# First layer of a two-layer macaron block: outputs seven slots behind instead of eight, contexts split three and one, low parts of the contexts moved up in VectorE's slot

### What does this kernel compute?

```python
def ffn(x, q_w, k_w, v_w, o_w, sel_v_w, sel_o_w, rs):     # H = 8 heads, E = 8 experts, D = P = 128, S = 512
    gate_v, gate_o = top-2-of-8 sigmoid gates of x, per head, times rs      # [B, S, H, E]
    xv  = einsum('bsd,hedp->bshep', x, v_w)
    v   = einsum('bshep,bshe->bhsp', xv, gate_v)
    att = softmax(q @ k.T * SCALE)
    ctx = einsum('bhqk,bhkp->bqhp', att, v)
    out = einsum('bshep,hepd->bsd', ctx[:, :, :, None, :] * gate_o[..., None], o_w)
    return out

x = x + 0.5 * ffn(layernorm(x), ...)      # "first layer", where the change acts
x = x + attention(layernorm(x), ...)      # 16 heads of 8
x = x + 0.5 * ffn(layernorm(x), ...)      # "second layer"
```

### Which lines change?

The outputs of a tile are made seven slots behind its scores instead of eight, so a head's first output tile falls into `k = 3` of the next head instead of `k = 0` of the one after it. TensorE makes three quarters of a context in `k = 1` and the last in `k = 2`, instead of two and two. VectorE takes the context's low part first in its slot `k = 3`, ahead of the outputs, the row maximum and the values. GpSimd makes the output side of the gates in slot 5 instead of 6.

```diff
-V_AHEAD, O_BEHIND, O_BEHIND_2 = 3, 8, 6
+V_AHEAD, O_BEHIND, O_BEHIND_2 = 3, 7, 6
 FIRST_SLOTS = range(-V_AHEAD, FULL + O_BEHIND + 1)
...
-FIRST_CONTEXT = ((), (0, 1), (2, 3), ())
+FIRST_CONTEXT = ((), (0, 1, 2), (3,), ())
...
-OUTPUT_WEIGHTS_SLOT = 6
+OUTPUT_WEIGHTS_SLOT = 5
...
                 if t == -1:
                     query(0)
                     split_early_values(0)
+                if k == 3 and 1 <= g <= H:
+                    context(g - 1)
                 if 0 <= t - O_BEHIND - 1 < FULL - 1:
                     outputs(t - O_BEHIND - 1)
...
                 if t + V_AHEAD < FULL:
                     values(t + V_AHEAD)
-                if k == 3 and 1 <= g <= H:
-                    context(g - 1)
                 if 0 <= t - 1 < FULL:
                     pt_rest(t - 1)
...
-                if k == (QT - 1 if g == 1 else 1) and 1 <= g <= H:
+                if k == (2 if g == 1 else 1) and 1 <= g <= H:
                     output_gates(g - 1)
```

### Where does the old version spend its time?

How to read it: one execution, slowest core, us unless ns; L and a number is a source line. 1 busy time by engine, 2 the same in 40 slices (tenths; PEclk the granted TensorE clock), 3 DMA queues, 4 the chain that set the end, 5 groups by cost and what they waited for, 6 DMA issues and landing times.

```text
span 370.5 us, 6985 instructions; the slowest of 8 cores (368.2 to 370.5 us)
## 1 busy us (share of the span) xinstructions
PE 353.2 (95%) x1935; PEld 276.6 (75%) x1935; DVE 294.9 (80%) x856; ACT 290.6 (78%) x855; POOL 234.9 (63%) x421
## 2 busy tenths in 40 slices
PE   5989899999999999999998999999889999999997
PEld 5857677878888888786666777766478888888886
DVE  3789968787889787769968988858897787787775
ACT  3658898989999998977678766775768888888874
POOL 1065679999999999996818101010257777887784
PEclk9989999999999999999999999999999999999999
DMA  5767235554453429644512231140003053525330
GB/s 133 200 195 220 85 87 152 190 175 167 138 204 124 162 85 256 217 169 184 162 73 72 59 73 43 34 140 0 2 3 113 2 227 129 217 110 230 114 116 14
DMA packets 27961, 46.99 MB, mean 127 GB/s; under 512 B 2065, under 2 KB 22930, under 8 KB 23826
## 3 DMA queue, kind: packets, MB, share of 16 engines
q1 hardware_dynamic: 27778, 46.54, 38.8%
q10 hardware_dynamic: 144, 0.00, 0.0%
HBM read 26.81 MB, written 16.91 MB: 118 GB/s over the span
## 4 chain that ended last, share of the span: by engine, by line
PE 74%; DVE 16%; ACT 5%; issue 3%; DMA 1%; POOL 1%; SPq 0%; DVEq 0%; ACTq 0%; POOLq 0%
PE bank L578 15%; PE bank L580 14%; PE bank L579 14%; PE bank L655 5%; PE bank L874 4%; PE bank L860 4%; PE bank L839 4%; DVE vt L1527 3%; PE bank L670 3%; PE bank L669 3%; PE bank L668 3%; DVE mmax L1615 2%; DVE ot L1543 2%; DMA selraw<-in_L_ffn_sel_o_w 1%; ACT vt L1096 1%
## 5 line engine op out<-in xcount | busy, mean ns | idle before, releaser
L1527 DVE SCALAR_TENSOR_TENSOR vt<-bank,gate,vt 128x128 f32<-128x128 f32 x256 | 72.2, 343 | 28.4 <-ACT vt L1096 27.6
L1096 ACT ACTIVATE vt<-bank,gate 128x128 f32<-128x128 f32 x256 | 73.3, 383 | 8.4 <-PE bank L580 4.4
L1801 POOL TENSOR_TENSOR vt<-vt 128x256 f32<-128x256 f32 x64 | 47.9, 748 | 46.5 <-DVE vt L1527 46.5
L1129 ACT ACTIVATE ot<-bank,gn 128x128 f32<-128x128 f32 x192 | 55.3, 383 | 8.5 <-PE bank L580 6.9
L1543 DVE SCALAR_TENSOR_TENSOR ot<-bank,gn,ot 128x128 f32<-128x128 f32 x180 | 50.3, 342 | 5.1 <-ACT ot L1129 5.1
L1615 DVE TENSOR_REDUCE mmax<-bank 128x1 f32<-128x512 f32 x64 | 41.0, 685 | 6.1 <-PE bank L839 5.9
L578 PE MATMUL bank<-wv,xhl 128*128 128x512 f32 x108 | 44.2, 409 | 1.4 <-ACT vt L1096 0.6
L1204 ACT ACTIVATE pm<-bank 128x512 f32<-128x512 f32 x64 | 34.1, 609 | 14.0 <-PE bank L860 14.0
L1575 DVE TENSOR_TENSOR pt<-bank,pt 128x512 fp32r<-128x512 f32 x48 | 33.0, 687 | 14.0 <-ACT pt L1117 13.7
L580 PE MATMUL bank<-wv,xhl 128*128 128x512 f32 x108 | 43.0, 398 | 0.0
L579 PE MATMUL bank<-wv,xhl 128*128 128x512 f32 x108 | 42.7, 395 | 0.0
(11 more groups left out here) (220 smaller groups left out, 861.5 us busy)
## 6 DMA issues: line engine op xcount, KB each, us to landing
wv_split<-wv SPq DMA_DIRECT2D x8, 1024.0 KB, 5.3
wo_split<-wo SPq DMA_DIRECT2D x8, 1024.0 KB, 7.7
wo<-wo_split SPq DMA_DIRECT2D x8, 1024.0 KB, 5.8
wv<-wv_split SPq DMA_DIRECT2D x6, 1024.0 KB, 8.6
rawv<-in_L_ffn_v_w SPq DMA_DIRECT2D x8, 512.0 KB, 6.4
rawo<-in_L_ffn_o_w SPq DMA_DIRECT2D x8, 512.0 KB, 9.0
wv_third<-wv_split SPq DMA_DIRECT2D x2, 1024.0 KB, 6.6
alone_k<-qk SPq DMA_DIRECT2D x28, 64.0 KB, 2.0
```

Source lines behind the costliest of these rows:

```text
L1096: last = activation(vt[:, w % 2, e * P:(e + 1) * P], o[:, e * P:(e + 1) * P], ACT.Copy, scale=gate[:, f, k, h * E + e:h * E + e + 1])
L1129: last = activation(ot[:, u % 3, e * D:(e + 1) * D], o[:, e * D:(e + 1) * D], ACT.Copy, scale=gn[:, j % 2, k, e:e + 1])
L1527: last = v.scalar_tensor_tensor(o, p[:, e * P:(e + 1) * P], gate[:, f, k, h * E + G + e:h * E + G + e + 1], o, ALU.mult, ALU.add)
L1801: own.then(g_.tensor_tensor(a[:, 0:2 * P], a[:, 0:2 * P], a[:, 2 * P:4 * P], ALU.add)._wait_ge(v_dve, w + 1))
```

### What were the times without the change?

| | before |
|---|---|
| time, median of 3 runs | 371.1 us (371.06 to 371.15) |
| the profiled execution's own time | 372.08 us |
| its span | 370.5 us |
| spans of the eight cores | 368.2 to 370.5 us |
| TensorE busy | 353.2 us, 95% |
| VectorE busy | 294.9 us, 80% |
| ScalarE busy | 290.6 us, 78% |
| GpSimd busy | 234.9 us, 63% |

### What was predicted before the run?

The prediction took TensorE and GpSimd together to set the pace in the first layer's steady slots. It summed 2.9 us late, less 1.4, less 0.7, plus 0.4 to about +1.2 us: 372.3 us, range 369.7 to 374.6.

### Did it help?

The kernel now needs 3.2% more time.

The changed kernel takes 383.0 us (median of four runs, 382.49 to 385.21) against 371.1 us before; the ratio is 1.0324, with a 95% interval of 1.0279 to 1.0369. It is slower by 11.9 us. The profiled execution's span is 381.7 us, against 370.5.

What follows compares the result with a forecast made beforehand.

Steps and rivals of the forecast that it cites:

- TensorE and GpSimd set the pace together: First layer's steady slots: TensorE has no idle time, GpSimd is busy 38.1 of 40 us; both set the pace.
- TensorE is 2.9 us late once, for the last head's weights: Last low output weights from GpSimd: ready at 166.8 behind one more fold, TensorE's place 163.87, so 2.9 us late.
- The stalls for the context hide behind GpSimd's: Each head's first outputs: waits for the context's low part, a few tenths at most, are covered by GpSimd's stalls.
- The few tenths: Each head's first outputs: low context ready at 130.2 at the earliest, outputs issued at 130.11; a few tenths at most.
- The 0.4 us put down once for the context in the drain: Drain after the last scores: the context's chain adds 0.4 us, once.
- Less 1.4 us, since the drain is one tile shorter: Drain after the last scores: one output tile, six matmuls, already done earlier, saving about 1.4 us of TensorE.
- Less 0.7 us, since GpSimd makes the gates in slot 5: GpSimd's queue: making the gates in slot 5, where it waits 0.69 us, gets 0.7 us back.
- The strongest way to the other side, 369.7 us,: GpSimd's backlog does not bind, drain shorter by 1.4 us: 369.7 us; chance of faster by over 0.2% was 0.28.

### Why was the prediction wrong?

Forecast was 372.3 us, 1.2 us slower, with a range up to 374.6; measured was 383.0, 11.9 us slower. The direction was right, and so was the suspect, GpSimd's low output weights; the size missed by ten times. The mechanism was right for one wait only, and the count of the waits was wrong.

The main cause: with outputs seven slots behind, the first outputs of each of the eight heads come up before two subtractions that they read have ended, the low part of the output weights (GpSimd's for all heads but the last) and VectorE's low part of the context. TensorE, which had no idle time in the steady part of this stage, loses 10.9 us at these eight places (2.61, 1.00, 0.81, 0.87, 0.98, 1.47, 1.58 and 1.58 us) where it lost 0.8 before. The low weights come last at heads 0 and 2 to 5 (6.7 us), the low context at heads 1, 6 and 7 (4.2 us). With the outputs back at eight slots and all else as changed the kernel took 376.5 us, ratio 1.0109 against 1.0324: the one number is worth 8.0 us with the rest of the change in place. With both waits relaxed to the high parts at seven slots it took 375.9 us, ratio 1.0091.

Point by point:

- *TensorE and GpSimd set the pace together.* Half right. GpSimd's queue is full, busy for 37.8 of 40 us here too, and this is why the weights come late. But with TensorE's wait for the low weights alone taken away, and all of GpSimd's work left in, no idle time of over 0.12 us was left at heads 2 to 5 and 6.3 us came back (ratio 1.0153). Over these eight heads the queue hurts through this wait, not by its length.
- *TensorE is 2.9 us late once, for the last head's weights.* This is the step that failed. The wait was worked out at one head, the last whose weights GpSimd makes (head 6), and counted once, as if GpSimd's lateness were a debt paid a single time. The runs showed a wait for the weights at five heads instead, 0, 2, 3, 4 and 5, 6.7 us in all. At head 6 itself they ended at 173.57, 0.5 us behind TensorE's place (172.84 + 0.23) and not 2.9, and the wait there was for the context. The trace of before already had the reason. The outputs one slot ahead of the heads' first outputs start at 72.09, 91.72, 110.92, 130.11 and 149.34 for heads 1 to 5, 3.9 us before the first outputs themselves, and the weights end behind each of them, by 0.24, 0.26, 0.72, 1.45 and 1.66 us. The lead grows smaller because GpSimd needs longer for a head than TensorE: from head 2 to head 5 it had no gap of over 0.12 us in its queue, and its weights ended every 19.7 us (91.98 to 151.00) while TensorE's first outputs came every 19.2 (95.64 to 153.26), so the lead went from 3.7 us at head 1 to 2.3 at head 5 and 0.8 at head 6. With outputs seven slots behind, this lead is spent from the start: GpSimd's folds also waited for VectorE for 1.10, 0.68, 1.14 and 1.40 us between 61 and 79 us, and from head 2 to head 5 TensorE and GpSimd both take 20.3 us for a head (weights 97.22 to 158.24), TensorE waiting for the weights at each and GpSimd for VectorE for 0.29, 0.23 and 1.04 us in between.
- *The stalls for the context hide behind GpSimd's.* They do at heads 0 and 2 to 5, where the weights come 0.4 to 1.9 us later. At heads 1, 6 and 7 the context comes last, and these cost 1.00, 1.58 and 1.58 us. With the low context's wait alone relaxed 2.4 us came back (ratio 1.0260). The few tenths held at heads 2 to 5 once the weights were out of the way (0.20 us there with the weights' wait alone relaxed). The 0.4 us put down once for the context in the drain was 1.58 us at each of two heads. The estimate took the durations of copy and subtraction, but not what surrounds them: at head 1 VectorE began the subtraction only 0.9 us after the copy's end (76.37 against 75.50), since its subtraction before that took 1.70 us instead of 0.68 (the last section has the rows), and at heads 6 and 7, in the drain, no values' matmuls (six, about 1.4 us) stand between the last quarter of the context and the outputs.
- *Less 1.4 us, since the drain is one tile shorter.* There is no such gain to count. TensorE has the same 1,935 matmuls; a tile moved ahead shortens the drain only by what it adds to the slots before, which had no idle time to fill. The losses at the heads and the lower clock together add 11.6 us, and from head 0's context to the next layer the kernel takes 11.5 more, which leaves no room for it.
- *Less 0.7 us, since GpSimd makes the gates in slot 5.* Wrong in sign. The wait of 0.69 us is gone, but in GpSimd's queue the gates now stand ahead of the last subtraction of head 0's weights, which ends 3.6 us behind the context (51.46 to 55.04) instead of 2.1 (52.18 to 54.24). So the stall at head 0 is the longest of all, 2.61 us, and behind it the granted clock of the slowest core was 0.59 for 4 us, 1.6 us more.
- *VectorE's order was not priced.* Taking the context's low part first looked like a gain only. It waits for ScalarE's copy and holds back the read of an output bank that TensorE needs. Alone in the kernel before it cost 3.3 us (ratio 1.0088); behind the outputs instead, at eight slots and with the contexts in three quarters and one, the kernel took 371.7 us, ratio 1.0005. In the changed kernel only 0.24 us of this cost shows, at head 1; at the other heads VectorE has read the bank by the time that TensorE wants it (97.85 against 98.25 at head 2). So the 8.0 us of the seven slots were measured with this order in place, and the two numbers are not independent shares of the 11.9.
- *The strongest way to the other side, 369.7 us,* asked that GpSimd's early start and gaps absorb one more fold. At heads 0 and 2 to 5 they did not: TensorE lost 0.8 us or more to the weights at each.

On the clock, the Trainium skill, "TensorE: Matmul & The Clock Gate", section "What's actually happening", says that TensorE runs at 2.4 GHz when busy and at 1.2 GHz by default, and that activity releases the throttle. On five of the eight cores the trace agrees: on core 0 the clock was at 0.50, the level of 1.2 GHz, from 56 to 59 us, and matmuls of 0.39 us became 0.63, after the stretch in which TensorE was busy for 1.54 of 4 us; in the kernel without the wait for weights, where it was busy for 3.78 us of that stretch, the clock stayed at 1.00. But core 3 was busy for 1.50 of 4 us in the same execution and kept 1.00, and core 4, which kept it too, was the fastest of the eight (378.4 us).

What stays open: seven slots with the low context behind the outputs and with the weights' subtraction earlier in GpSimd's queue was not tried. The runs do not show why the clock fell on some cores and not on others. Nor was the end of the stage taken apart: GpSimd's clearing of four buffers in slots 34 to 37 now falls among the last folds, and the next layer's first transposes wait 0.9 us for VectorE.

### What carries over to other kernels?

Before moving a consumer one slot nearer to its producers, write down for every repeat (each head here) when each operand is ready and when it is first read; the smallest slack says whether it can move, and a negative one is paid at every repeat, not once, when the producer is no faster than the consumer. Compare their periods too: a lead that shrinks from repeat to repeat is spent, not kept. An engine without idle time gains nothing from a shorter drain, so there is nothing to set against such stalls. An item put first in an in-order queue should be ready by then; if it still waits, whatever stands behind it waits too, and that may free a buffer that the bottleneck needs.

### What did the runs show of the hardware?

GpSimd's subtraction of 128x512 took 1.75 us (135.78 to 137.53) where it began during VectorE's subtraction of two operands in SBUF (L1486, here 0.89 us long instead of 0.68), against a median of 1.31; VectorE's subtraction from PSUM (L1511) kept its 0.68. The Trainium skill, "GPSIMD Engine Reference", section "1. Specifications", says that GpSimd shares its SBUF interfaces with VectorE, "contention with DVE instructions in a 2-port perf mode or with two SBUF inputs"; the trace agrees. At heads 2 to 4 the change brought exactly these two together, VectorE's first (GpSimd's took 1.74, 1.76 and 1.75 us); an estimate from these durations is that 0.45 us of each stall of 0.8 to 1.0 us is that.

At head 1 they met the other way round, and VectorE's was the one drawn out. Timeline after:

```profile
74.60 1.29 POOL L1796 TENSOR_TENSOR wo<-rawo,wo 128x512 fp32r<-128x512 f32 x1
74.74 1.70 DVE L1486 TENSOR_TENSOR wv<-rawv,wv 128x512 fp32r<-128x512 f32 x1
74.90 0.60 ACT L1083 ACTIVATE chl<-bank 128x512 fp32r<-128x512 f32 x1
...
76.37 0.68 DVE L1511 TENSOR_TENSOR chl<-bank,chl 128x512 fp32r<-128x512 f32 x1
```

The copy ended at 75.50, and VectorE could start on the low context only at 76.37: most of the stall of 1.00 us at this head. With both waits relaxed VectorE's came first at head 1 and took 0.77 us, and TensorE's loss there was 0.55 us; with the outputs at eight slots and the low context first GpSimd's came first, VectorE's took 1.70, and the loss was 1.36.

Behind the stalls of 2.5 us at head 0 the granted clock fell on five of the eight cores of the changed kernel, and on three of the eight (1, 2 and 7) with the low context's wait alone relaxed. Behind the stalls of up to 1.4 us it stayed at 1.00 in this stage on the profiled cores.
